# Moving the last 8 of 50 row-fetch groups from one phase of a graph network into the next

### What does this kernel compute?

```python
x = _layernorm(x + _L2_gnn_ref(x, edge_index, edge_attr_128, ...), axis=-1)   # x3
...
def _L3_gnn_ref(h, W, b, alpha, gamma, beta, src, dst):                      # h = x3
    h_neigh = jax.ops.segment_sum(h[src], dst, num_segments=N)
    deg = jax.ops.segment_sum(jnp.ones_like(dst, dtype=h.dtype), dst, num_segments=N)
    out = (h_neigh + h) / (deg + 1.0)[:, None]
    out = out @ W.T + b
    a = jax.nn.sigmoid(alpha)
    out = out * a + h * (1.0 - a)
    ...                                                                      # layernorm
x = _layernorm(x + _L3_gnn_ref(x, ...), axis=-1)
```

### What does the change do?

The transformer fetches and sends 42 of the 50 groups. The other 8 are fetched and sent by GpSimd at the head of the neighbour-sum phase, into buffers of their own; they end with a semaphore for which SyncE waits before it loads the first group of `edge_rows`. In that phase the sums' stages of SyncE, VectorE, ScalarE and TensorE get a lag of 8, so that tick m handles own block m and sum group m - 8.

```diff
 def segment_sum_phase(..., beside=None, late=None):
+    ahead = AHEAD if late else 0
...
                 def load_rows(g):
+                    if g == 0 and late:
+                        sp.wait_ge(late.done, 1)
                     if g >= SS:
                         sp.wait_ge(s["summed"], (g - SS + 1) * GT)
...
-                    pipeline(EG, (load, 0), (load_rows, 0), *also("sync"))
+                    pipeline(EG, (load, ahead), (load_rows, ahead), *also("sync"))
...
+                if late:
+                    late.issue(pool)
                 if linear:
                     pipeline(EG, (scatter, 0))
...
-                    pipeline(EG, (masks, 0), *also("vector"))
+                    pipeline(EG, (masks, ahead), *also("vector"))
...
-                    pipeline(EG, (copy, 0), *also("scalar"))
+                    pipeline(EG, (copy, ahead), *also("scalar"))
...
-                    pipeline(EG, (sum_up, 0), *also("tensor"))
+                    pipeline(EG, (sum_up, ahead), *also("tensor"))
...
+LATE = 8
+AHEAD = 8
...
-                pipeline(EG, (fetch, 0), (send, 2))
-                for g in range(EG - RF, EG):
+                pipeline(EG - LATE, (fetch, 0), (send, 2))
+                for g in range(EG - LATE - RF, EG - LATE):
                     pool.wait_ge(k.scattered[g % RF], sent(g))
...
+class LateRows:
...
+        self.rows = k.sb(st, "late_rows", [P, LATE, GT, D])
+        self.done = k.sem(st, "late_done")
...
+        def fetch(i):
+            for j in range(GT):
+                t = (EG - LATE + i) * GT + j
+                k.nc.gpsimd.indirect_dma_start(
+                    out=self.rows[:, i, j, :], out_offset=None, in_=k.x3,
+                    in_offset=bass.IndirectOffsetOnAxis(ap=self.src_idx[:, t:t + 1], axis=0))\
+                    .then_inc(k.gathered[i % XS], 16)
...
+        def send(i):
+            pool.wait_ge(k.gathered[i % XS], in0[i % XS] + i // XS * 16 * GT + 16 * GT)
+            if i >= 2:
+                pool.wait_ge(k.scattered[RF + i % 2], sent(i - 2))
+            for j in range(GT):
+                t = (EG - LATE + i) * GT + j
+                k.nc.gpsimd.indirect_dma_start(
+                    out=k.edge_rows, out_offset=bass.IndirectOffsetOnAxis(ap=self.by_src.eid[:, t:t + 1], axis=0),
+                    in_=self.rows[:, i, j, :], in_offset=None).then_inc(k.scattered[RF + i % 2], 16)
...
+        pipeline(LATE, (fetch, 0), (send, 2))
+        for i in range(LATE - 2, LATE):
+            pool.wait_ge(k.scattered[RF + i % 2], sent(i))
+        pool.sem_inc(self.done, 1)
...
+            late = LateRows(k, meaning, by_src, src_idx)
             segment_sum_phase(k, by_dst, k.edge_rows, D, None, k.agg, "mean", None, beside=own_part,
+                              late=late)
```

More of the change, by code:

```diff
@@ L622, in segment_sum_phase @@
 def segment_sum_phase(k, order, table, width, index, dest, tag, weigh, project=None, bias=None,
-                      beside=None):
+                      beside=None, late=None):
     linear = index is None
+    ahead = AHEAD if late else 0
     nc = k.nc
@@ L826, in _ @@
                 if project is None:
-                    pipeline(EG, (sum_up, 0), *also("tensor"))
+                    pipeline(EG, (sum_up, ahead), *also("tensor"))
                 else:
                     pipeline(EG, (turn, 1), (product, 2), (sum_up, 0), *also("tensor"))
-        clear_semaphores(nc, sems + (beside.sems if beside else []))
+        clear_semaphores(nc, sems + (beside.sems if beside else []) + ([late.done] if late else []))
 class Order:
@@ L1238, in send_payloads @@
         pool.wait_ge(k.scattered[RF + g % 2], sent(g))
+    for g in range(EG):
+        k.scatter_base[RF + g % 2] += 16 * GT
 def capsules_phase(k):
@@ L2459, with transformer_phase @@
 XS = 4
-def transformer_phase(k, by_src):
+LATE = 8
+AHEAD = 8
+def transformer_phase(k, by_src, src_idx):
     nc = k.nc
@@ L2482, in transformer_phase @@
         unit = k.sb(st, "tf_unit", [1, 2, EG], I32)
-        src_idx = k.sb(st, "tf_src_idx", [P, T], I32)
         hidden = sb("hidden", [P, 2, NB, 4 * P])
@@ L2500, in transformer_phase @@
         in0, out0 = list(k.gather_base), list(k.scatter_base)
-        for g in range(EG):
+        for g in range(EG - LATE):
             k.gather_base[g % XS] += 16 * GT
@@ L2691, in transformer_phase, with __init__, issue, sent @@
         clear_semaphores(nc, [x for norm in norms for x in norm.sems] + list(s.values()))
+class LateRows:
+    def __init__(self, k, st, by_src, src_idx):
+        self.k, self.by_src, self.src_idx = k, by_src, src_idx
+        self.rows = k.sb(st, "late_rows", [P, LATE, GT, D])
+        self.done = k.sem(st, "late_done")
+    def issue(self, pool):
+        k = self.k
+        in0, out0 = list(k.gather_base), list(k.scatter_base)
+        for i in range(LATE):
+            k.gather_base[i % XS] += 16 * GT
+            k.scatter_base[RF + i % 2] += 16 * GT
+        def sent(i):
+            return out0[RF + i % 2] + i // 2 * 16 * GT + 16 * GT
+        def fetch(i):
[18 more added lines that the diff above has]
+        pool.sem_inc(self.done, 1)
 class OwnPart:
@@ L3060, in build @@
                               k.bo_parts, second_input)
-        transformer_phase(k, by_src)
+        src_idx = k.sb(st, "src_idx", [P, T], I32)
+        transformer_phase(k, by_src, src_idx)
         own_part = OwnPart(k, st)
@@ L3064, in build @@
             own_part.begin(meaning)
-            segment_sum_phase(k, by_dst, k.edge_rows, D, None, k.agg, "mean", None, beside=own_part)
+            late = LateRows(k, meaning, by_src, src_idx)
+            segment_sum_phase(k, by_dst, k.edge_rows, D, None, k.agg, "mean", None, beside=own_part,
+                              late=late)
         mean_layer_phase(k, own_part, out)
```

### Where does the old version spend its time?

The page is one execution under the profiler, slowest core; times in us unless marked ns, Lnnn a source line. Parts: engine busy times, 40 slices in busy tenths (PEclk is TensorE's granted clock), DMA queues, the critical chain, the costliest instruction groups (busy, mean ns, idle before and its releaser), DMA issues. The chain is left out here.

```text
span 6012.8 us, 71536 instructions
## 1 busy us (share of the span) xinstructions
PE 3537.6 (59%) x20319; PEld 2816.2 (47%) x20430; DVE 3822.2 (64%) x11225; ACT 2479.8 (41%) x5939; POOL 2959.1 (49%) x2732
## 2 busy tenths in 40 slices
PE   5888665773111467630666326675999956764443
PEld 1455455772000355530656215554777735664443
DVE  9877545995222466522777656665777735667998
ACT  0344355993000255520222114543666632224666
POOL 0577603721777432376777227772555554551221
PEclk9999877996555688855888656657999977886666
DMA  8333396873444677621555637883555526874553
GB/s 340 80 91 95 105 361 225 252 252 100 138 145 146 206 254 246 203 85 42 154 151 155 224 74 265 269 267 136 172 176 176 178 92 207 269 258 177 190 190 143
DMA packets 595688, 1095.80 MB, mean 182 GB/s; under 512 B 107826, under 2 KB 350917, under 8 KB 588982
## 3 DMA queue, kind: packets, MB, share of 16 engines
q1 hardware_dynamic: 487924, 894.84, 45.1%
q0 software_dynamic: 99200, 170.26, 9.6%
q10 hardware_dynamic: 8172, 26.13, 1.1%
HBM read 677.02 MB, written 426.29 MB: 183 GB/s over the span
## 5 line engine op out<-in xcount | busy, mean ns | idle before, releaser
L1910 PE MATMUL ro_end<-vals,end_mask 128*2 128x128 f32 x1600 | 240.9, 316 | 568.0 <-DVE vals L1774 472.2
L2077 POOL DMA_INDIRECT sc_rows<-layer,node_idx x400 | 391.0, 977 | 156.1 <-issue 121.6
L1910 PEld LDWEIGHTS ro_end<-vals,end_mask 128*2 128x2 f32 x1600 | 147.3, 96 | 652.4 <-DVE vals L1774 483.4
L2550 POOL DMA_INDIRECT tf_edge_x<-x,tf_src_idx x200 | 192.4, 962 | 366.4 <-SPq L2533 317.3
L2635 ACT ACTIVATE tf_hidden<-tf_h_ps,tf_b 128x512 f32<-128x512 f32 x392 | 269.1, 688 | 230.5 <-PE tf_h_ps L2674 220.1
L1234 POOL DMA_INDIRECT sorted<-payload,rank x200 | 198.9, 994 | 324.5 <-POOLq L70 259.7
L1936 PE MATMUL ro_acc<-vals,ro_mask 128*126 128x128 f32 x1600 | 248.4, 320 | 186.7 <-ACT ro_square L1868 139.9
L2674 PE MATMUL tf_h_ps<-tf_x_t,tf_w 128*128 128x512 f32 x784 | 348.4, 597 | 16.6 <-ACT tf_hidden L2635 15.4
L2686 PE MATMUL tf_o_ps<-tf_w,tf_hidden 128*128 128x128 f32 (+1 forms) x3136 | 358.0, 275 | 0.0
L2686 PEld LDWEIGHTS tf_o_ps<-tf_w,tf_hidden 128*128 128x128 f32 (+1 forms) x3136 | 353.9, 192 | 0.5 <-issue 0.5
L1712 POOL DMA_INDIRECT ro_far<-layer,w_far x200 | 212.9, 1064 | 286.5 <-DVE ro_y L1751 225.9
(11 more groups left out here) (481 smaller groups left out, 11752.3 us busy)
## 6 DMA issues: line engine op xcount, KB each, us to landing
ro_mask<-masks SPq DMA_DIRECT2D x100, 504.0 KB, 4.5
si_both<-layer SPq DMA_DIRECT2D x48, 1024.0 KB, 6.2
ro_far<-far SPq DMA_DIRECT2D x75, 512.0 KB, 6.0
ro_both<-both SPq DMA_DIRECT2D x75, 512.0 KB, 6.0
agg<-zeros SPq DMA_DIRECT2D x48, 512.0 KB
x<-zeros SPq DMA_DIRECT2D x48, 512.0 KB
mom_x<-in_x_dram SPq DMA_DIRECT2D x48, 512.0 KB, 9.8
mom_agg<-agg SPq DMA_DIRECT2D x48, 512.0 KB, 8.1
```

The lines of the kernel that those rows point to most:

```text
L1910: mm = nc.tensor.matmul(end_ps[0:2, j, :], k.end_mask[:, t, :], k.vals[:, t, :], start=True, stop=True, skip_group_check=True)
L2077: nc.gpsimd.indirect_dma_start(out=rows[:, g % SC, c * GT + j, :], out_offset=None, in_=k.layer1, in_offset=bass.IndirectOffsetOnAxis(ap=k ...
```

### What were the times without the change?

| | |
|---|---|
| median of 3 runs | 6011.11 us (6008.51 to 6015.02) |
| profiled execution, its own time | 6014.63 us |
| span of its trace | 6012.8 us |
| mean granted TensorE clock | 0.780 |
| transformer phase, first to last row fetch | 4228.3 to 4943.9 us |
| last row send of that phase starts | 4959.25 us |
| first and last start of the carried-sum matmuls | 4985.6 and 5418.7 us |
| busy share over the span: PE, DVE, ACT, POOL | 59%, 64%, 41%, 49% |

### What happened to the run time?

Run time went up by 0.55%.

The changed kernel takes 6044.51 us (median of 8 runs, 6032.89 to 6053.64) against 6011.44 us (8 runs, 6008.51 to 6015.02): a ratio of 1.0055, 95% interval 1.0044 to 1.0066. It is 33 us slower. The profiled execution took 6052.62 us, with a span of 6050.8 us and a mean granted clock of 0.774.

What follows compares the result with a forecast made beforehand. The prediction saw a serial hand-over where the change acts, with GpSimd's issues ahead of the sums: +44 us late start less 27 us returned by ticks with sums alone gave +17 us, so 6029 us, range 6006 to 6044.

Steps and rivals of the forecast that it cites:

- The hand-over: Between the last x3 store and the next phase's first load, only GpSimd works; the next phase was to begin 44 us earlier.
- The sums' start: In the neighbour-sum phase, the first sum was to follow near 5029 against 4984.5 before, 44 us later.
- The estimate of 82 to 92 us for the issues: At the head of GpSimd's neighbour-sum queue, 64 DMA issues at 0.96 to 1.13 us plus 0.3 us gap each.
- Mixed ticks kept at 8.7 us: In the neighbour-sum phase, ticks 8 to 49 carry both own part and sums and should keep 8.7 us each.
- the alternative: Neighbour-sum phase bound by DMA bytes alone: mixed ticks 8.0 us, 30 us more returned, 5999 us; faster by over 0.2% had 0.12.
- The two terms of the hand-over: At the earlier phase's end: the last store's landing, 6 us or so, and the semaphore clearing, about 6 us.
- the return at the end of the sums: The last 8 ticks, carrying sums alone, were to return about 7.5 x 3.6 = 27 us.
- the forecast four scatters: In the last 8 ticks, GpSimd's four scatters were to set the tick at about 5.1 us.

### Why the direction was right and the size wrong

The forecast was 6029 us, slower, within 6006 to 6044; the kernel took 6044.5 us, just outside.

**The main cause.** Fetching and sending the last 8 groups costs GpSimd 64 issues wherever they stand, and the sums need all of them. In the kernel before, part of that work ran under the transformer's last blocks: groups 42 to 45 were fetched at 4838.7, 4855.6, 4885.5 and 4899.3 us, 16 of the 64 issues, and groups 42 and 43 were sent by 4909.2 us, 8 more, all ahead of the last x3 store at 4912. Only the other 40 were exposed (4909.6 to 4960.2 us, 51 us without a gap). Taking them away brought the phase boundary 43.0 us forward and not 51, because now the last x3 store ends the phase: from its issue to the next phase's first load 14.0 us pass (4916.48 to 4930.47). After the change all 64 issues are exposed at the head of the next phase; they take 87 us, and the first sum comes 86.2 us later within it. At 1.27 us from issue to issue (81 us for 64 with nothing beside them), the 24 issues that had been covered are worth 30 us, an estimate from these rows. Two more terms of the late start, the 8 us not gained at the boundary and the 6 us by which the issues ran longer beside the own part, are about made up for by the 10.8 us gained in the sums' stretch and behind it; that leaves the 33 us. Moving the groups without the lag was just as slow (6050.1 us, ratio 1.006, section +32.9 us); moving only the last four without the lag, whose 32 issues had all been exposed before, made no measurable difference (ratio 1.001, interval 0.9995 to 1.0025; section +6.5 us).

**The hand-over, forecast 44 us shorter: right**, 43.0 us. **The sums' start, forecast 44 us later: right**, 43.2 us (86.2 - 43.0). The estimate of 82 to 92 us for the issues held (87 us). **Mixed ticks kept at 8.7 us: right**, 8.76 us; the alternative, that the phase is bound by DMA bytes and mixed ticks would fall to 8.0 us, did not come about. The two terms of the hand-over, about 6 us for the last store's landing and about 6 us for the clearing, came to 14.0 us together.

**The step that failed** is the return at the end of the sums, where the last 8 ticks carry sums alone: "That returns about 7.5 x 3.6 = 27 us". It put the cost of the own part's last stores for the loads behind them at nothing. The sums' stretch shortened by 9.6 us only, which leaves 17 us missing, more than the 15.5 us by which the forecast was short. One lone tick lasted 18.3 us. Its mask load waited behind the own part's stores of the last block, 106 partitions each. With these two stores cut into 96 and 10 partitions that tick took 6.2 us, the sums' stretch shortened by 26.0 us, close to the forecast, and the kernel took 6034.9 us. The agreement is partly luck, as the parts differ: a lone tick took 4.7 us and not 5.1, since it is held by the chain of matmuls and ScalarE's copies and not by the forecast four scatters, and one wait of 5.0 us was left. In the kernel before, nothing stood behind these stores but the end of the phase, so no row of the sums showed their price. The lag put six groups' mask loads behind them. The first window below is of the kernel before, as these stores run out; the second is of the changed kernel, just before the awaited mask load lands at 5427.9 us (stretch, length, busy us and count of PE, PEld, DVE, ACT, POOL, then granted clock, DMA share, GB/s):

```profile
5426.00:5430.00 4.00, 0.00 (x0) 0.00 (x0) 0.00 (x0) 0.00 (x0) 0.00 (x0) 0.62 0.13 52
```

```profile
5424.00:5428.00 4.00, 0.00 (x0) 0.00 (x0) 0.05 (x1) 0.00 (x0) 0.00 (x0) 0.50 0.13 50
```

So the trace of the kernel before did show how slowly such stores run, outside the rows that were read for the forecast.

Why such a store is slow can be read where one is alone in flight. This is the x3 store of the same last block in the changed kernel, issued at 4916.48 us:

```profile
4920.00:4924.00 4.00, 0.00 (x0) 0.00 (x0) 0.00 (x0) 0.00 (x0) 0.00 (x0) 0.50 0.13 51
```

A share of 0.13 of 16 engines is two engines, and 434 KB at 51 GB/s take 8.5 us, an estimate for one such store; two take 17 us by it. The Trainium skill, page "DMA: Bandwidth & Descriptors", section "Why a DMA increments its semaphore by 16 and not by 1", says that a transfer uses the largest number of engines up to 16 that divides the slowest dimension of both its sides. For 106 that is 2, and the trace agrees: a share of 0.13.

**What the lag was worth.** Under the late issues eight own ticks ran while the sums had to wait. But a mixed tick costs 8.7 us and a lone own tick about 8.1 us, a lone sum tick 4.7 us. Run apart, the two cost 12.8 us in place of 8.7, so pulling them asunder can pay only while the sums have to wait anyway. With the lag alone, all groups fetched as before, the kernel took 6054.0 us, 1.0067 times the time before. In the changed kernel the lag also made the issues 6 us longer (87 against 81 us), and SyncE stood still for 42 us because the eight ticks were done too early. A lag of 13 cut that wait to 5.5 us and the section by 16 us in one trace; its times (median 6039.5 us, 6005 to 6047) don't prove a gain.

### What carries over to other kernels?

Before moving serial work out of a phase's end, count how much of it already runs under cover: only the exposed part is gained, while all of it may be exposed at the new place. Two streams whose shared tick costs little more than the longer one alone (8.7 against 8.1 us) should stay together. And look at what now queues behind a last transfer of odd size: as long as nothing came after it, its cost did not show.

### What did the runs show of the hardware?

Stores of 106 partitions x 4 KB ran at 50 to 52 GB/s with a DMA share of 0.13, and a load issued right behind two of them made its reader wait 17 us; with both stores cut to 96 and 10 partitions that wait was 5 us. 64 indirect DMA issues on GpSimd took 81 us alone, 1.27 us each, and 87 us beside the own part's work.
